# A state-space block: scratch rows kept five times, the pairs' loop written out, slots laid out anew

### Which function is being tuned?

```python
x = x + _L0_attn_ref(_layernorm(x), ...)   # 8 heads, 32 inner channels, 16 states each
x = x + _L0_ffn_ref(_layernorm(x), ...)    # top 2 of 8 experts, hidden size 256
# the mixer, for each head:
xz = einsum('blhd,hde->blhe', xh, W_in); xin, z = split(xz)
xc = silu(conv(xin) over 4 taps)
dtr, Bm, Cm = split(xc @ W_xp)
dt = softplus(dtr * W_dt + b_dt)
hstate = exp(dt_t * A) * hstate + dt_t * B_t * x_t     # along time
y_t = sum over n of hstate * C_t
out = ((y + Dp * xc) * silu(z)) @ W_out
```

### What was edited?

The scratch holds each tensor five times, one copy behind the other, and each store is made five times. The channels are put on the partitions in another order (inner index, head, and the four-way index s fastest), so that 128 partitions of a fetch read rows that lie four rows apart, through the copies, with one stride. With this order a state's partition no longer holds the same inner channel as the other states' in one fetch; the weights, the constants A, the matrix that adds up the states and the skip matrix are laid out to match. The loop over the middle pairs becomes a Python loop, whose two passes are written out as instructions. All slot tables are new; those of the experts and the routing are left out below.

```diff
@@ -58,40 +58,40 @@
 
 
 
-PE_AT = dict(turn=3, in0=4, in1=5, in2=6, in3=9, dtr=11, dt0=11, dt1=17, c=18, b=27, y=4, out=5, turn2=9,
-             route=10)
-
-ACT_AT = dict(norm=0, xnT=2, cv0=4, cv1=7, z0=8, silu=10, dtr=10, sp00=12, sp01=14, sp02=15, sp10=17, sp11=17,
+PE_AT = dict(turn=2, in0=3, in1=5, in2=6, in3=7, dtr=12, dt0=14, dt1=17, c=18, b=24, y=0, out=5, turn2=7,
+             route=9)
+
+ACT_AT = dict(norm=0, xnT=0, cv0=4, cv1=7, z0=8, silu=10, dtr=10, sp00=12, sp01=14, sp02=15, sp10=18, sp11=18,
               sp12=18, c=23, norm2=8, turn2=10, expo=13)
 
-DVE_AT = dict(stat0=0, stat1=1, stat2=2, dt0=33, dt1=38, gate0=42, gate1=11, x2=14, cstat0=14, cstat1=15,
+DVE_AT = dict(stat0=0, stat1=2, stat2=2, dt0=33, dt1=38, gate0=42, gate1=8, x2=14, cstat0=14, cstat1=15,
               cstat2=15)
 
-POOL_AT = dict(rstd=0, mul0=18, mul1=25, rstd2=5)
-
-SP_AT = dict(xt=11, store=13, residual=19, spread00=17, spread10=21, spread01=24, spread11=31)
-
...
-        spread = nc.dram_tensor("spread", [2, 2, NT, P, TOK], F32, kind="Internal").ap()
+        spread = nc.dram_tensor("spread", [2, 2, NT, COPIES, P, TOK], F32, kind="Internal").ap()
...
-            with eng.Fori(0, n_pairs - 2) as k:
+            for k in range(n_pairs - 2):
                 step(2 * k + 3, 2 * k + 2, 2 * k + 1, 2 * k, 1)
                 step(2 * k + 4, 2 * k + 3, 2 * k + 2, 2 * k + 1, 0)
...
-                sp.dma_start(spread[par, w, T, :, :], val[:, w, T, :]).then_inc(s_wr[w][T], 16)
+                for k in range(COPIES):
+                    sp.dma_start(spread[par, w, T, k, :, :], val[:, w, T, :]).then_inc(s_wr[w][T], 16)
 
             def fetch(c, i, par):
 
+
+
+
+
                 T, q, s = channel(i)
-                r = H * (NQ * s + q)
                 n = DI * c + i
                 for w, used in ((0, s_h), (1, s_dr)):
                     if i % DT == 0:
                         if not isinstance(c, int):
                             sp.compute_val(n - AHEAD + 1)
-                        sp.wait_ge(s_wr[w][T], 16 * (c + 1))
+                        sp.wait_ge(s_wr[w][T], 16 * COPIES * (c + 1))
                     nonneg(sp, used, n - AHEAD + 1)
-                    sp.dma_start(rows[:, w, i % AHEAD, :], spread[par, w, T, r:r + H, :].partition_broadcast(N)
+                    source = spread[par, w, T, :, :, :].rearrange("k (m s) t -> (k m) s t", s=NS)
+                    sp.dma_start(rows[:, w, i % AHEAD, :], source[H * q:H * q + P, s, :]
                                  ).then_inc(s_ld[w][i % AHEAD], 16)
 
             def step(ca, cb, cc, cd, par):
...
                                 pool.wait_ge(s_dt, 2 * ca + T + 1)
-                                nonneg(pool, s_wr[1][T], 16 * ca)
+                                nonneg(pool, s_wr[1][T], 16 * COPIES * ca)
                                 pool.tensor_tensor(val[:, 1, T, :], val[:, 0, T, :], xc[:, par, T, :],
                                                    ALU.mult).then_inc(s_dx, 1)
...
-                dve.tensor_tensor(wtap[:, k, :], cw_b[:, k, :],
-                                  win[:, 0:2 * DT, :].rearrange("p m h -> p (m h)"), ALU.mult)
+                for T in range(NT):
+                    taps, cols = (a[:, k, T * P:T * P + P].rearrange("p (l h s) -> p l h s", h=H, s=NS)
+                                  for a in (wtap, cw_b))
+                    dve.tensor_tensor(taps, cols, win[:, T * DT:T * DT + DT, :].rearrange("p (s l) h -> p l h s", s=NS),
+                                      ALU.mult)
             for T in range(NT):
...
+                                      head_of_x.unsqueeze(1).to_broadcast([P, N, H]), ALU.mult)
+                dve.tensor_scalar(wdtr[:, T, 0:H], head_of_x, wxp[:, T, 0:1], None, ALU.mult)
+                dve.tensor_scalar(skip[:, T, :], turn, chn[:, C_DP + T:C_DP + T + 1], None, ALU.mult)
...
-        for h in range(H):
-            c[h::H, K_YSEL + 32 * q + 8 * q + h] = 1
+        c[rows, K_YSEL + 32 * q + (rows + H * q) % 32] = 1
+    c[rows, K_HMX + rows // NS % H] = 1
+    c[rows, K_TURN + 32 * (rows % NS) + rows // NS] = 1
...
-    chan = np.concatenate([by_channel(a) for a in (L0_attn_conv_w, L0_attn_conv_b, L0_attn_W_xp,
-                                                   L0_attn_Dp, L0_attn_W_out)], axis=1)
+    def by_turn(a):
+
+        a = np.asarray(a)
+        a = a.reshape((H, NT, NS, DT // NS) + a.shape[2:])
+        return np.ascontiguousarray(np.moveaxis(a, (3, 0, 2, 1), (0, 1, 2, 3))).reshape(P, NT, -1)
+
+    def across(a):
+        return np.moveaxis(by_turn(a), 0, 2).reshape(NT, -1, P)
+
+    chan = np.concatenate([by_turn(a).reshape(P, -1) for a in (L0_attn_conv_b, L0_attn_W_xp, L0_attn_Dp)]
+                          + [by_channel(L0_attn_W_out)], axis=1)
+    state, head = rows // H, rows % H
+    a_log = np.stack([np.asarray(L0_attn_A_log)[head, DT * (i // DT) + NQ * (i % NS) + (state + i % DT // NS) % NQ, state]
+                      for i in range(DI)], axis=1)
     arrays = {
         "x_in": np.ascontiguousarray(L0_attn_x).reshape(-1, P),
         "consts_in": c,
         "chan_in": chan,
         "w_in_in": np.ascontiguousarray(L0_attn_W_in).reshape(P, 4 * DT),
-        "conv_w_in": np.transpose(np.asarray(L0_attn_conv_w), (2, 1, 0)).reshape(-1),
-        "w_dt_in": np.concatenate([np.transpose(np.asarray(L0_attn_W_dt)[:, 0, :], (1, 0)).reshape(-1),
-                                   np.transpose(np.asarray(L0_attn_b_dt), (1, 0)).reshape(-1)]),
-        "a_log_in": np.ascontiguousarray(np.transpose(np.asarray(L0_attn_A_log), (2, 0, 1))).reshape(P, DI),
+        "conv_w_in": np.moveaxis(across(L0_attn_conv_w), 1, 0).reshape(-1),
+        "w_dt_in": np.concatenate([across(np.asarray(L0_attn_W_dt)[:, 0, :]).reshape(-1),
+                                   across(L0_attn_b_dt).reshape(-1)]),
+        "a_log_in": a_log,
         "w_r_in": np.ascontiguousarray(L0_ffn_Wr),
         "b_r_in": np.tile(np.asarray(L0_ffn_br), TT).reshape(1, TT * E),
         "w_1_in": np.ascontiguousarray(L0_ffn_W1),
```

More of the change, by code:

```diff
@@ L68 @@
               cstat2=15)
-POOL_AT = dict(rstd=0, mul0=18, mul1=25, rstd2=5)
-SP_AT = dict(xt=11, store=13, residual=19, spread00=17, spread10=21, spread01=24, spread11=31)
[L74 to L94, removed]
+POOL_AT = dict(rstd=0, mul0=15, mul1=24, rstd2=4)
+SP_AT = dict(xt=6, store=13, residual=10, spread00=18, spread10=22, spread01=24, spread11=28)
@@ new lines @@
+ROUTE_AT = [27, 27, 27, 28, 28, 28, 28, 28, 29, 29, 29, 29, 29, 29, 29, 29, 29]
+HIDDEN_AT = [11, 15, 15, 16, 16, 18, 18, 19, 22, 22, 22, 22, 24, 25, 31, 31]
+RELU_AT = [12, 13, 15, 16, 17, 19, 19, 23, 25, 26, 26, 26, 27, 28, 31, 32]
+EXPERT_AT = [16, 16, 18, 18, 21, 21, 22, 22, 22, 23, 31, 31, 31, 31, 34, 35]
+SCALE_AT = [16, 20, 25, 26, 27, 30, 32, 35]
+ADD_AT = [15, 23, 24, 27, 27, 32, 35, 43]
+HIDDEN_LAST = [9, 9, 14, 15, 15, 16, 18, 19, 21, 21, 23, 25, 26, 27, 28, 30]
+RELU_LAST = [11, 12, 12, 13, 16, 16, 16, 18, 18, 20, 24, 28, 31, 31, 33, 34]
@@ L96 @@
+EXPERT_LAST = [16, 16, 16, 16, 18, 19, 21, 21, 24, 24, 27, 28, 31, 31, 34, 34]
+SCALE_LAST = [16, 16, 18, 23, 31, 31, 34, 37]
+ADD_LAST = [18, 19, 22, 25, 33, 33, 34, 41]
 Y_AT = 6
@@ L104 @@
 K_HM3 = K_ONE + 1
-K_END = K_HM3 + H
-C_CW, C_CB = 0, NT * TAPS
+K_HMX = K_HM3 + H
+K_TURN = K_HMX + H
+K_END = K_TURN + P
+COPIES = 5
+C_CB = 0
 C_XP = C_CB + NT
@@ L151, in build @@
         wdtr = sb("wdtr", [P, NT, 32])
-        wdt = sb("wdt", [64, NT, DT, H])
+        wdt = sb("wdt", [64, NT, DT // NS, H, NS])
         skip = sb("skip", [P, NT, P])
@@ L213, in build @@
         head_of_ch = cst[:, K_HM2:K_HM2 + H]
+        head_of_x = cst[:, K_HMX:K_HMX + H]
+        turn = cst[:, K_TURN:K_TURN + P]
         order = cst[:, K_ORD:K_ORD + TT * E].rearrange("p (t e) -> p t e", t=TT)
@@ L730, in _ @@
             wbc2 = wbc[:, :, :, :, :].rearrange("p b t n h -> p b t (n h)")
-            wdt2 = wdt[:, :, :, :].rearrange("p t d h -> p t (d h)")
+            wdt2 = wdt[:, :, :, :, :].rearrange("p t l h s -> p t (l h s)")
             wout2 = wout[:, :, :, :].rearrange("p t h i -> p t (h i)")
@@ L791, in softplus @@
                 dve.wait_ge(s_spa, 6 * c + 3 * T + 3)
-                nonneg(dve, s_wr[0][T], 16 * c)
+                nonneg(dve, s_wr[0][T], 16 * COPIES * c)
                 nonneg(dve, s_dx, 2 * (c - 1) + T + 1)
@@ L956, in _ @@
                                       wxp[:, T, 1 + N * b:1 + N * b + N].unsqueeze(2).to_broadcast([P, N, H]),
-                                      head_of_ch.unsqueeze(1).to_broadcast([P, N, H]), ALU.mult)
-                dve.tensor_scalar(wdtr[:, T, 0:H], head_of_ch, wxp[:, T, 0:1], None, ALU.mult)
+                                      head_of_x.unsqueeze(1).to_broadcast([P, N, H]), ALU.mult)
+                dve.tensor_scalar(wdtr[:, T, 0:H], head_of_x, wxp[:, T, 0:1], None, ALU.mult)
                 dve.memset(wdtr[:, T, H:32], 0.0)
-                dve.tensor_tensor(wdt[:, T, :, :],
```

(14 more changed lines are left out.)

### Where does the old version spend its time?

The page is one execution under the profiler, slowest core; times in us unless marked ns, Lnnn a source line. Parts: engine busy times, 40 slices in busy tenths (PEclk is TensorE's granted clock), DMA queues, the critical chain, the costliest instruction groups (busy, mean ns, idle before and its releaser), DMA issues.

```text
span 675.3 us, 9664 instructions
## 1 busy us (share of the span) xinstructions
PE 553.2 (82%) x2448; PEld 273.2 (40%) x2448; DVE 532.8 (79%) x883; ACT 441.5 (65%) x870; POOL 443.9 (66%) x404
## 2 busy tenths in 40 slices
PE   1654663589998999989788999899989986799696
PEld 0212110324553455435452555345534544255364
DVE  4019899998998989999588989999988987985300
ACT  2434753488778868686568867787778774475254
POOL 0016566567896788678566888588966895587132
PEclk9966866698999899999979999989997997799699
DMA  7049999998999999999999999999998999790000
GB/s 211 0 133 281 280 311 311 266 235 236 270 274 265 235 273 264 269 243 260 260 249 209 252 298 296 236 233 289 291 270 223 264 279 281 199 245 12 16 1 16
DMA packets 93752, 152.50 MB, mean 226 GB/s; under 512 B 9902, under 2 KB 23366, under 8 KB 93702
## 3 DMA queue, kind: packets, MB, share of 16 engines
q1 hardware_dynamic: 93702, 151.98, 86.6%
HBM read 141.46 MB, written 10.49 MB: 225 GB/s over the span
## 4 chain that ended last, share of the span: by engine, by line
PE 31%; issue 7%; DVE 5%; ACT 5%; POOL 3%; DMA 2%; SPq 1%; POOLq 0%; DVEq 0%; ACTq 0%
PE ps_c L675 8%; PE ps_c L656 7%; PE ps_y L598 4%; PE ps_ab L604 3%; DVE state L763 3%; PE ps_dr L656 2%; PE ps_ab L675 2%; DMA rows<-spread 2%; PE ps_c L670 1%; ACT scaled L513 1%; POOL prod L399 1%; PE ps_c L688 1%; ACT xn L477 1%; DVE ps_dr L744 1%; POOL rstdc L430 1%
## 5 line engine op out<-in xcount | busy, mean ns | idle before, releaser
L399 POOL TENSOR_TENSOR prod<-state,cmat 128x512 f32<-128x512 f32 x256 | 323.1, 1275 | 102.9 <-DVE state L763 88.4
L467 ACT ACTIVATE rows<-rows,neg_a 128x512 f32<-128x512 f32 x256 | 176.4, 720 | 42.8 <-DMA rows<-spread 36.2
L744 DVE TENSOR_TENSOR ps_dr<-rows,ps_ab 128x512 f32<-128x512 f32 x256 | 173.4, 677 | 17.4 <-PE ps_ab L604 9.4
L763 DVE TENSOR_TENSOR_SCAN state<-rows,carry,ps_dr 128x512 f32<-128x512 f32 x128 | 162.7, 1272 | 5.5 <-ACT rows L467 4.1
L763 DVE TENSOR_TENSOR_SCAN state<-rows,ps_dr 128x512 f32<-128x512 f32 x128 | 155.0, 1211 | 7.8 <-ACT rows L467 6.7
L656 PE MATMUL ps_c<-xn2T,w 128*128 128x512 f32 x224 | 128.5, 657 | 7.4 <-ACT hid L503 7.4
L675 PEld LDWEIGHTS ps_c<-w,hid 128*128 128x128 f32 x896 | 113.4, 194 | 35.8 <-issue 35.6
L675 PE MATMUL ps_c<-w,hid 128*128 128x128 f32 x896 | 124.3, 284 | 0.0
L503 ACT ACTIVATE hid<-ps_c,b 128x512 f32<-128x512 f32 x112 | 77.2, 689 | 59.0 <-PE ps_c L656 58.8
L442 POOL TENSOR_TENSOR acc<-scaled,acc 128x512 f32<-128x512 f32 x56 | 71.2, 1272 | 19.1 <-ACT scaled L513 17.2
L598 PE MATMUL ps_y<-prod,cst 128*32 128x512 f32 x512 | 77.0, 677 | 4.4 <-POOL prod L399 4.4
(11 more groups left out here) (102 smaller groups left out, 501.7 us busy)
## 6 DMA issues: line engine op xcount, KB each, us to landing
rows<-spread SPq DMA_DIRECT2D x512, 256.0 KB, 7.3
spread<-val SPq DMA_DIRECT2D x32, 256.0 KB, 7.5
xt<-x_in SPq DMA_DIRECT2D x8, 256.0 KB, 4.8
xres<-x_in SPq DMA_DIRECT2D x8, 256.0 KB, 6.8
block_out<-acc SPq DMA_DIRECT2D x8, 256.0 KB, 2.3
w<-w_in SPq DMA_DIRECT2D x1, 1024.0 KB
cw_b<-conv_w_in SPq DMA_DIRECT2D x1, 512.0 KB, 4.1
cst<-consts_in SPq DMA_DIRECT2D x1, 158.0 KB, 2.6
```

The costliest lines, as they stand in the source:

```text
L399: pool.tensor_tensor(prod[:, n_mod(i), :], state[:, n_mod(i), :], cmat[:, par, :], ALU.mult).then_inc(s_pr, 1)
L467: act.activation(rows[:, 0, i % AHEAD, :], rows[:, 0, i % AHEAD, :], ACT.Exp, scale=neg_a[:, d:d + 1]).then_inc(s_de, 1)
L744: dve.tensor_tensor(ps_dr[i % DRB][:, :], rows[:, 1, i % AHEAD, :], ps_ab[par][:, :], ALU.mult).then_inc(s_dr, 1)
L763: dve.tensor_tensor_scan(state[:, n_mod(i), :], rows[:, 0, i % AHEAD, :], ps_dr[i % DRB][:, :], initial, ALU.mult, ALU.add).then_inc(s_h, 1)
```

### How long did it take before?

| what | value |
|---|---|
| median of 3 runs | 678.36 us (673.73 to 679.39) |
| profiled execution: its time, its span | 677.1 us, 675.3 us |
| VectorE busy | 532.8 us (79%) |
| TensorE busy | 553.2 us (82%) |
| GpSimd, ScalarE busy | 443.9 us, 441.5 us |
| queue q1: bytes, share of 16 engines' span | 151.98 MB, 86.6% |
| HBM read, written | 141.46 MB, 10.49 MB |
| first and last start of a scan | 52.1 us, 614.5 us |

### What was expected?

It took VectorE and the DMA queue to share the limit mid-kernel. Sum: 678.4 - 6.4 (loop turn) - 11 (faster fetches) - 8 (slots) + 8 (store bursts), about 661 us; predicted 660 us, range 632 to 700 us.

### Did it help?

Slower: a run takes 1.3% more time than it did.

The changed kernel takes 688.74 us (median of 4 runs, 687.33 to 691.35) against 678.88 us (4 runs, 673.73 to 679.71): a ratio of 1.013, interval 1.0081 to 1.0179. It is slower by 1.3%, about 9 us.

A forecast was written before the change was run, and what follows sets the result against it.

The forecast's parts named there:

- The standstill at the loop's turn: Between the scan at 327.81 us and the next drive at 335.47: writing the loop out was to remove 6.4 us.
- A faster fetch: Broadcast fetches in the scans: spread rows at 340 GB/s or more give back 0.19 us on perhaps 60 of 256 channels, 11 us.
- New slots: Later slots for the second half's writes, earlier ones for normalization and residual: perhaps 8 us more of waits removed.
- The bursts of stores: Each burst of five scratch writes costs about 0.5 us, on 32 bursts, half of it hidden: 8 us added.
- a landing of 7.3 us is close to the lead of seven scans: Mid-kernel fetches: they land 7.3 us after issue, close to the seven scans of lead that a ring of eight allows.
- The strongest way to a slower kernel: Queue limited by bytes, not hot rows: 22.0 MB per chunk at 276 GB/s take 80 us against 70; kernel near 755 us.

### Why was the prediction wrong?

The main cause of the slower kernel is the four extra stores of each write. A chunk has four such writes, two tensors in two halves, and each is now a burst of five stores on the one queue that also brings the rows to the recurrence. With one store instead of five from the third of the eight chunks on (the other copies then keep old rows), and everything else of the change in place, the kernel took 662.83 us, a ratio of 0.9713 to the kernel before, where the changed kernel's is 1.013: about 28 us (24 to 32). The rest of the change gains 2.9%, between 19 and 20 us.

The forecast was 660 us: from 678.4, four terms that come to 661. The measured 688.74 us lie inside its range of 632 to 700 us, but on the other side of the kernel before. One by one:

- **The standstill at the loop's turn, 6.4 us less: right, a little small.** The kernel before with only the loop written out took 673.02 us, ratio 0.9854, 10 us less (7 to 13).
- **A faster fetch, 11 us less: right in direction, and in size by luck.** Reading 128 different rows moves about 385 GB/s at 66 to 90 us where eight rows read sixteen times moved 276. With the old fetch put back into the changed kernel it took 705.89 us, ratio 1.0307, 12 us more (6 to 18); in the kernel with one store the old fetch cost 12 us too. The reasoning does not bear the size. I spread 0.19 us over 60 channels, but in chunk 0 of the kernel before only eight channels in a row ran at that pace, which makes 1.5 us. I blamed the repeated rows; the runs show that the old form of fetch is slower, and not whether the rows or the form of the address pattern make it so. The loss through the old fetch differs from run to run: chunk 0 took 67.3 us in one and 73.8 us in another with the same fetch and stores.
- **New slots (the tables of when each piece of work is issued), 8 us less: wrong, nothing.** The changed kernel with the old slot tables took 686.36 us, ratio 1.0059 (1.002 to 1.0098), against 1.013 (1.0081 to 1.0179): the new tables gained nothing and may have cost up to some 9 us. In the traces chunks 1 to 7 took 498.2 with the old and 498.9 us with the new.
- **The bursts of stores, 8 us more: this is the step that failed.** I put a burst at 0.5 us and hid half of it, 0.25 us for each of 32. 28 us measured with one store over the bursts of six chunks, 24 of them, is 1.2 us each; 24.3 us in the traces of chunks 1 to 7 give 1.0 us each.
- **The start: left out of the sum.** Ahead of the first scan nothing hides the stores. From the first store to the first fetch 9.31 us pass instead of 5.17, and the first scan starts 7.3 us later. Of this, 2.8 us lie ahead of the first store (41.05 against 38.28 us). They are not the stores': in all seven traces with the loop written out, the kernel before among them (40.50), the first store came at 39.7 to 41.7 us. Whether the writing out or the execution moves it is open. From the first store to the first scan 18.4 us pass instead of 13.9, and 17.4 where each burst is one transfer: this part is the stores', and mostly their bytes.

Why the burst was mis-sized: I compared averages. A chunk's 22 MB over 70 us are 315 GB/s, under the 385 that the queue reached. But all four bursts stand in 31 us of a chunk, and there 20 stores and 28 fetches ask for 406 GB/s, as much as the queue's highest slices in this kernel show (400 to 410). The fetches land after a median of 8.6 us there, and up to 10.5, where they take 5.2 and at most 5.9 in the kernel with one store. They are also issued late, as SyncE is busy with stores: a row of the third chunk landed 13.7 us after its slot was free, where it took 9.6 in the kernel before and 5.1 with one store. So VectorE waits for rows, and ScalarE too, whose later work then comes behind: one scan waited for a decay whose row had landed 5 us before ScalarE came to it. My sentence that a landing of 7.3 us is close to the lead of seven scans was wrong as well: seven scans of 1.71 us are 12 us, and it is this lead that stores in front of a fetch use up.

The mean busy share of the queue fell, 79.2% after 86.6%, while the waits rose: VectorE waited 24.2 us for decays (10.8 before) and 22.6 us for fetched rows (0.4 before, but 6.5 for TensorE at the first channel, where 10.3 of the 22.6 stand).

Two things add up in a burst: SyncE issues five transfers for 2.4 to 3.6 us and no fetch meanwhile, and their bytes stand ahead of the fetches. With the five copies written by one transfer of the same bytes the kernel took 678.35 us, ratio 0.9966, about 11 us less (7 to 15; 6.9 in the traces of chunks 1 to 7), while one store took 28 off. So the larger part is the bytes. The split is rough: the one transfer stands in all eight chunks and the one store in six, and the one transfer also moves the bytes in another order. The Trainium skill ("DMA: Bandwidth & Descriptors", section "Issuing engines are not separate DMA queues") says that the time to start transfers on a sequencer is usually small beside the transfer itself. For one store of the changed kernel this agrees, 0.5 to 0.7 us to issue and 6.3 to land; five in a row on the sequencer that also issues the fetches were not small in their effect.

The strongest way to a slower kernel was named, but for another reason: that bytes, and not rows read again and again, limit the queue, at 276 GB/s, with about 755 us. The changed kernel's queue moved 385 to 410, so that rate is refuted. The Trainium skill ("HBM Reference", section "Specifications (TRN2)") states about 425 GB/s for one core that streams alone; the highest slices of the changed kernel's bursts show 410, which lies under such a ceiling and near it. The mean of a chunk, 308 to 321 GB/s, never came near; the second half of its crowded part did, with 391.

In the traces the terms close roughly on chunks 1 to 7: loop -10.3 us (495.1 to 484.8), strided fetch -9.4 (508.3 to 498.9), stores +24.3 (474.6 to 498.9), together +4.6 against the +3.8 measured. The start adds 7.3. What is not explained is why the old fetch stays at 235 to 300 GB/s for so long in chunk 0 and costs less in the later chunks; no run separates that.

### What carries over to other kernels?

Size added transfers over the stretch in which they are issued, with everything else that the queue must bring in that stretch, and not over the period; then compare the lead that the ring of buffers leaves with the time from a free buffer to the landing of its next row, the delay of the issue included. A falling busy share and a shorter median landing did not tell of the loss; the waits of the consumers did. When data is duplicated to make a read cheaper, price the writes where nothing hides them (the start), and try writing the copies with one transfer: here that alone took back 1.6%.

### What did the runs show of the hardware that was not expected?

- Fetches of 256 KB in packets of 2 KB that read eight DRAM rows sixteen times each moved 235 to 300 GB/s from 66 to 84 us in four kernels (the kernel before, the same with its loop written out, and the changed kernel with the old fetch, with five stores and with one). The same size from 128 different rows, 8 KB apart, moved about 385 GB/s in the same stretch. From 66 to 96 us the queue's busy share was near 100% both times (106.8% with the old fetch in the changed kernel, 98.0% with the new), so that share does not tell the two apart.
- The issue of a fetch on SyncE took 514 ns at least in the form with the repeated rows (597 in the median) and 319 ns in the form with one stride (432).
- At the turn of a loop of two passes VectorE stood still for 6.4 us; with the loop written out the kernel took 10 us less (7 to 13), and no wait for issue came in its place.
- Five stores of 256 KB took SyncE 2.4 to 3.6 us to issue, one transfer of the same 1.25 MB about 0.5 us; the kernel took 1.6% less.
